# Graph network layer on one core: two-pair broadcast loads, a deeper ring of squares, squares of A one batch further ahead

**Trace summary.** The page is one execution under the profiler, slowest core; times in us unless marked ns, Lnnn a source line. Parts: engine busy times, 40 slices in busy tenths (PEclk is TensorE's granted clock), DMA queues, the critical chain, the costliest instruction groups (busy, mean ns, idle before and its releaser), DMA issues.

```text
span 2919.7 us, 56288 instructions
## 1 busy us (share of the span) xinstructions
PE 2865.9 (98%) x12873; PEld 1819.4 (62%) x12873; DVE 2705.0 (93%) x4624; ACT 2849.2 (98%) x1669; POOL 2517.1 (86%) x1348
## 2 busy tenths in 40 slices
PE   6999999999999999999999999999999999999998
PEld 3655666656666666666666666666666666666665
DVE  4988999989999999999999999999899999999998
ACT  7999999999999999999999999999999999999997
POOL 5878898888898898988888988989889889889887
PEclk8999999999999999999999999999999999999999
DMA  9999999999999999999999999999999999999993
GB/s 256 273 280 269 283 286 288 289 272 296 294 283 293 289 285 287 287 293 282 279 297 289 289 283 290 299 286 289 273 279 292 294 289 290 288 278 298 289 282 139
DMA packets 192677, 822.99 MB, mean 282 GB/s; under 512 B 28688, under 2 KB 61456, under 8 KB 127120
## 3 DMA queue, kind: packets, MB, share of 16 engines
q1 hardware_dynamic: 111376, 556.35, 61.4%
q10 hardware_dynamic: 81280, 266.40, 36.1%
HBM read 814.25 MB, written 8.39 MB: 282 GB/s over the span
## 4 chain that ended last, share of the span: by engine, by line
PE 39%; DMA 32%; POOL 15%; SPq 7%; issue 6%; DVE 1%; POOLq 0%; DVEq 0%; ACT 0%
DMA sq_wide<-squares 27%; PE filt_ps L622 16%; POOL factor L290 13%; PE z_ps L612 12%; PE filt_ps L616 10%; SPq L206 6%; DMA squares<-adj_sq 5%; DVE product L385 1%; POOL rstd L274 0%; POOL x_bd L263 0%; SPq L209 0%; PE filt_ps L630 0%; POOL xc L275 0%; POOL adj_sq L269 0%; DVE yt L393 0%
## 5 line engine op out<-in xcount | busy, mean ns | idle before, releaser
L290 POOL TENSOR_TENSOR factor<-sq_wide,rft 128x1024 f32<-128x1024 f32 x1024 | 2399.4, 2367 | 378.4 <-DMA sq_wide<-squares 313.6
L622 PE MATMUL filt_ps<-h,weights_sb 64*128 64x512 f32 x4096 | 1934.6, 602 | 0.1
L616 PE MATMUL filt_ps<-h,weights_sb 64*128 64x512 f32 x4096 | 1885.1, 595 | 30.1 <-DVE product L385 17.2
L385 DVE SCALAR_TENSOR_TENSOR product<-filt_ps,b_col,factor 128x512 f32<-128x512 f32 x2048 | 1521.0, 743 | 185.0 <-PE filt_ps L622 114.0
L393 DVE TENSOR_REDUCE yt<-product 128x4 f32<-128x512 f32 x2048 | 1382.5, 678 | 1.5 <-issue 1.5
L616 PEld LDWEIGHTS filt_ps<-h,weights_sb 64*128 64x128 f32 x4096 | 746.1, 187 | 572.8 <-issue 408.3
L612 PE MATMUL z_ps<-gauss,weights_sb 64*128 64x512 f32 x4096 | 1095.3, 600 | 1.9 <-ACT soft L525 1.9
L525 ACT ACTIVATE soft<-z_ps,weights_sb 128x2048 f32<-128x2048 f32 x512 | 1028.7, 2009 | 22.5 <-PE z_ps L612 22.0
L533 ACT ACTIVATE h<-soft 128x2048 f32<-128x2048 f32 x512 | 1000.1, 1953 | 9.6 <-PE filt_ps L622 9.6
L612 PEld LDWEIGHTS z_ps<-gauss,weights_sb 64*128 64x128 f32 x4096 | 559.2, 187 | 287.6 <-issue 77.6
L622 PEld LDWEIGHTS filt_ps<-h,weights_sb 64*128 64x128 f32 x4096 | 642.3, 185 | 116.7 <-PE filt_ps L616 0.9
(11 more groups left out here) (40 smaller groups left out, 338.6 us busy)
## 6 DMA issues: line engine op xcount, KB each, us to landing
sq_wide<-squares SPq DMA_DIRECT2D x512, 1024.0 KB, 15.5
dist_wide<-distances ACTq DMA_DIRECT2D x1016, 256.0 KB, 8.8
squares<-adj_sq SPq DMA_DIRECT2D x512, 8.0 KB
x_sb<-x_t SPq DMA_DIRECT2D x64, 64.0 KB, 9.3
adj_sb<-distances SPq DMA_DIRECT2D x64, 64.0 KB, 16.7
out_t<-out_sb SPq DMA_DIRECT2D x64, 64.0 KB, 16.5
dist_wide<-distances SPq DMA_DIRECT2D x8, 256.0 KB, 4.9
weights_sb<-weights SPq DMA_DIRECT2D x1, 545.5 KB, 6.1
```

Of the source, the lines that this page charges most:

```text
L290: nc.gpsimd.tensor_tensor(factor[:, n % R_RING, :, :].rearrange("p u (c j) -> p u c j", c=GROUPS), sq_wide[:, p % RING, :, n % 2, :].rearr ...
L385: nc.vector.scalar_tensor_tensor(out=product[:, c, :], in0=filt_ps[:, c, :], scalar=b2_col[:, 0:1], in1=factor[:, n % R_RING, c % 2, :], o ...
L616: return nc.tensor.matmul(filt_ps[:, c, :], w2_sb[0:M, :], h[0:M, buf, c, :], start=True, stop=False).then_inc(half_done, 1)
L622: return nc.tensor.matmul(filt_ps[:, c, :], w2_sb[M:P, :], h[M:P, buf, c, :], start=False, stop=True).then_inc(filt_ready, 1)
```

**Starting point.**

| | before |
|---|---|
| median of three runs | 2912.71 us (2903.95 to 2931.81) |
| profiled execution, its own time | 2921.78 us |
| its span | 2919.7 us |
| TensorE matmul busy | 2865.9 us (98%) |
| ScalarE busy | 2849.2 us (98%) |
| VectorE busy | 2705.0 us (93%) |
| GpSimd busy | 2517.1 us (86%) |
| bytes moved | 822.99 MB, mean 282 GB/s |

**Reference program.**

```python
offsets = jnp.linspace(0.0, 5.0, 64); width = offsets[1] - offsets[0]
h = jnp.maximum(_layernorm(x, axis=-1), 0.0)
g = jnp.exp(-0.5 / (width * width) * (A[:, :, :, None] - offsets) ** 2)   # b i j 64
f = ssp(jnp.einsum('bijg,fg->bijf', g, W1) + b1)                          # ssp = softplus - ln 2
Wf = (jnp.einsum('bijf,gf->bijg', f, W2) + b2) * A[:, :, :, None]
rf = jnp.einsum('bjd,fd->bjf', h, Wa)
y = jnp.einsum('bjf,bijf->bif', rf, Wf * A[:, :, :, None])                # so A squared weights the filter
y = ssp(y @ Wd1.T + bd1) @ Wd2.T + bd2
return x + y
```

**Modification.** Three things change together. The broadcast loads bring two pairs at once: the distances as 2 transfers of 0.5 MB for two pairs instead of 4 of 0.25 MB (8 KB rows instead of 4 KB), the squares as one of 2 MB instead of two of 1 MB (16 KB rows instead of 8 KB). The ring of squares holds eight pairs instead of four, a whole batch, so that in batch b the squares of b + 1 are loaded at pairs 1, 3, 5 and 7, and all eight pairs of batch 0 are issued at the start. GpSimd squares A of batch b + 2 at its tile 10 instead of that of b + 1 at tile 1, SyncE stores it at pair 6 instead of pair 2, and A and x of b + 2 are loaded at pair 1 instead of pair 0. A branch for large inputs, which is not taken here, has its VectorE steps moved.

```diff
--- before.py
+++ after.py
@@ -13,7 +13,7 @@
 TILES = QUARTERS * QT
 PAIRS = TILES // 2
 CHUNKS = 4
-RING = 4
+RING = 8
 D_RING = 8
 R_RING = 4
 CUTOFF = 5.0
@@ -30,7 +30,7 @@
 
 SLOT_FIRST, SLOT_SECOND = 2, 5
 STEP_STATS, STEP_EXP, STEP_LN = 6, 3, 4
-TILE_X_BD2, TILE_SQUARES, TILE_RSTD, TILE_NORM = 0, 1, 2, 3
+TILE_X_BD2, TILE_SQUARES, TILE_RSTD, TILE_NORM = 0, 10, 2, 3
 SLOTS = 4
 
 
@@ -129,8 +129,9 @@
         flag_set = sem("flag_set")
         adj_squared = sem("adj_squared")
         squares_stored = sem("squares_stored")
-        dist_in = [sem(f"dist_in_{k}") for k in range(D_RING)]
-        sq_in = [sem(f"sq_in_{k}") for k in range(RING)]
+        dist_first = sem("dist_first")
+        dist_in = [sem(f"dist_in_{k}") for k in range(D_RING // 2)]
+        sq_in = [sem(f"sq_in_{k}") for k in range(RING // 2)]
         sq_done = sem("sq_done")
         gauss_done = sem("gauss_done")
         z_ready = sem("z_ready")
@@ -172,10 +173,6 @@
         def slots_before(b):
             return FIRST_SLOTS + SLOTS * b
 
-        def loads_of(b, p, copies, ring):
-
-            return 16 * copies * ((PAIRS // ring) * b + p // ring + 1)
-
         def by_two(b, p):
 
             return (PAIRS // 2) * b + p // 2 + 2
@@ -189,12 +186,17 @@
                 flat = distances[b, :, :, :, :].rearrange("k u t (r e) -> (k u t r) e", e=N)
                 sp.dma_start(adj_sb[:, buf, :], flat).then_inc(batch_in[buf], 16)
 
-            def load_dist(b, p):
-
-                t = 2 * (p % 2)
+            def load_dist(p, landed):
+
                 for u in range(2):
                     sp.dma_start(dist_wide[u * M:(u + 1) * M, p, :, :],
-                                 distances[b, p // 2, u, t:t + 2, :].partition_broadcast(M)).then_inc(dist_in[p], 16)
+                                 distances[0, 0, u, 2 * p:2 * p + 2, :].partition_broadcast(M)).then_inc(landed, 16)
+
+            def load_dist_of_two(p):
+                for u in range(2):
+                    sp.dma_start(dist_wide[u * M:(u + 1) * M, p:p + 2, :, :].rearrange("m p t e -> m (p t e)"),
+                                 distances[0, p // 2, u, :, :].rearrange("t e -> (t e)").partition_broadcast(M)
+                                 ).then_inc(dist_in[p // 2], 16)
 
             def store_squares(b):
                 sp.wait_ge(adj_squared, b + 1)
@@ -205,39 +207,38 @@
                         to = squares[b, 2 * k:2 * k + 2, u, :, :].rearrange("p t (r e) -> p (t r) e", e=N)
                         sp.dma_start(to, rows).then_inc(squares_stored, 16)
 
-            def load_squares(b, p):
-                sp.dma_start(sq_wide[:, p % RING, :, :, :],
-                             squares[b, p, :, :, :].partition_broadcast(P)).then_inc(sq_in[p % RING], 16)
+            def load_squares_of_two(b, p):
+
+                sp.dma_start(sq_wide[:, p:p + 2, :, :, :].rearrange("f p u t e -> f (p u t e)"),
+                             squares[b, p:p + 2, :, :, :].rearrange("p u t e -> (p u t e)").partition_broadcast(P)
+                             ).then_inc(sq_in[p // 2], 16)
 
             def batch(b, odd, following, last):
                 for p in range(PAIRS):
                     g = b * PAIRS + p
-                    if p == 2 and not last:
-                        store_squares(b + 1)
-                    ahead = p + RING
-                    if not last or ahead < PAIRS:
-                        if ahead == PAIRS:
+                    if p % 2 == 1 and not last:
+                        if p == 1:
                             sp.wait_ge(squares_stored, STORES * (b + 2))
                         sp.wait_ge(factor_done, 2 * g + 2)
-                        load_squares(b + ahead // PAIRS, ahead % PAIRS)
-                    if p == 0 and following is not None:
-
-                        sp.wait_ge(centred, b + 1)
-                        sp.wait_ge(adj_squared, b + 1)
+                        load_squares_of_two(b + 1, p - 1)
+                    if p == 1 and following is not None:
+
                         load(following, odd)
+                    if p == 6 and following is not None:
+                        store_squares(following)
 
             sp.sem_inc(out_written, OUT_CREDIT)
-            load_dist(0, 0)
+            load_dist(0, dist_first)
             load(0, 0)
             sp.dma_start(weights_sb[:, :], weights).then_inc(weights_in, 16)
-            load_dist(0, 1)
+            load_dist(1, dist_in[0])
             load(1, 1)
             store_squares(0)
-            load_dist(0, 2)
-            load_dist(0, 3)
+            load_dist_of_two(2)
             sp.wait_ge(squares_stored, STORES)
-            for p in range(RING):
-                load_squares(0, p)
+            for p in range(0, PAIRS, 2):
+                load_squares_of_two(0, p)
+            store_squares(1)
 
             def store(b, count):
                 sp.wait_ge(slot_done, count)
@@ -285,14 +286,14 @@
 
                 t = b * TILES + n
                 p = n // 2
-                pool.wait_ge(sq_in[p % RING], loads_of(b, p, 1, RING))
+                pool.wait_ge(sq_in[p // 2], 16 * (b + 1))
                 pool.wait_ge(filt_taken, TAKEN_CREDIT - 2 * (R_RING - 1) + 2 * t)
                 nc.gpsimd.tensor_tensor(
                     factor[:, n % R_RING, :, :].rearrange("p u (c j) -> p u c j", c=GROUPS),
-                    sq_wide[:, p % RING, :, n % 2, :].rearrange("p u (c j) -> p u c j", c=GROUPS),
+                    sq_wide[:, p, :, n % 2, :].rearrange("p u (c j) -> p u c j", c=GROUPS),
                     rft[:, odd, None, None, :].broadcast_to([P, 2, GROUPS, N]), ALU.mult).then_inc(factor_done, 1)
 
-            def batch(b, odd, last):
+            def batch(b, odd, ahead, last):
 
                 pool.wait_ge(slot_done, slots_before(b))
                 for n in range(TILES):
@@ -301,9 +302,9 @@
                         add_bd2(b, odd)
                     if last:
                         continue
-                    if n == TILE_SQUARES:
-                        pool.wait_ge(batch_in[1 - odd], loads_to(b + 1, 1 - odd))
-                        square_adj(b + 1, 1 - odd, STORES * (b + 1))
+                    if n == TILE_SQUARES and ahead:
+                        pool.wait_ge(batch_in[odd], loads_to(b + 2, odd))
+                        square_adj(b + 2, odd, STORES * (b + 2))
                     if n == TILE_RSTD:
                         centre(b + 1, 1 - odd)
                     if n == TILE_NORM:
@@ -317,11 +318,13 @@
             pool.wait_ge(cleared, 4)
             centre(0, 0)
             normalise(0)
+            pool.wait_ge(batch_in[1], LOADS)
+            square_adj(1, 1, STORES)
             with pool.Fori(0, B - 3, 2) as even:
                 for odd in range(2):
-                    batch(even + odd, odd, False)
-            batch(B - 2, 0, False)
-            batch(B - 1, 1, True)
+                    batch(even + odd, odd, True, False)
+            batch(B - 2, 0, False, False)
+            batch(B - 1, 1, False, True)
 
         @block.vector
         def _(dve):
...
...
@@ -489,15 +492,15 @@
 
         @block.scalar
         def _(act):
-            def load_dist(b, p):
-
-                t = 2 * (p % 2)
+            def load_dist_of_two(b, p):
+
                 for u in range(2):
-                    act.dma_start(dist_wide[u * M:(u + 1) * M, p % D_RING, :, :],
-                                  distances[b, p // 2, u, t:t + 2, :].partition_broadcast(M)).then_inc(dist_in[p % D_RING], 16)
-
-            def first_square(p):
-                act.wait_ge(dist_in[p], loads_of(0, p, 2, D_RING))
+                    act.dma_start(dist_wide[u * M:(u + 1) * M, p:p + 2, :, :].rearrange("m p t e -> m (p t e)"),
+                                  distances[b, p // 2, u, :, :].rearrange("t e -> (t e)").partition_broadcast(M)
+                                  ).then_inc(dist_in[p // 2], 16)
+
+            def first_square(p, landed):
+                act.wait_ge(landed, 32)
                 nc.scalar.activation(sq[:, p, :, :], dist_wide[:, p, :, :], ACT.Square,
                                      bias=offs_col[:, 0:1]).then_inc(sq_done, 1)
 
@@ -507,11 +510,9 @@
 
             def squares_of_two(b, p):
 
-                d = p % D_RING
                 act.wait_ge(gauss_done, by_two(b, p) - 1)
-                act.wait_ge(dist_in[d], loads_of(b, p, 2, D_RING))
-                act.wait_ge(dist_in[d + 1], loads_of(b, p + 1, 2, D_RING))
-                nc.scalar.activation(sq[:, :, :, :], dist_wide[:, d:d + 2, :, :], ACT.Square,
+                act.wait_ge(dist_in[p // 2], 32 * (b + 1))
+                nc.scalar.activation(sq[:, :, :, :], dist_wide[:, p:p + 2, :, :], ACT.Square,
                                      bias=offs_col[:, 0:1]).then_inc(sq_done, 1)
 
             def gaussians_of_two(b, p):
@@ -559,10 +560,10 @@
                     if p % 2 == 1 and follows(p + 3):
```

(21 more changed lines are left out.)

**Outcome.** Slower: a run takes 5.9% more time than it did.

The changed kernel takes 3088.13 us, the median of four runs (3076.03 to 3106.7), against 2917.85 us (2903.95 to 2931.81) for the kernel before: a ratio of 1.0589, 95% interval 1.0513 to 1.0665. The prediction was 2888 us. The profiled execution has a span of 3074.2 us. Every ratio of one kernel's time to another's in this document is taken over fast runs against runs of the kernel before made alongside, so it differs a little from the quotient of two medians that stand here.

A forecast was written before the change was run, and what follows sets the result against it. It took ScalarE's idle time, from late transfers on 97.5% filled engines, as the most to win: 2921.8 us minus 25 (middle), minus about 12 (20 to 200 us), plus about 4 (start), say 2888; 2866 to 2912 in 8 of 10.

The forecast's parts named there:

- the 25 us of waiting that were to vanish in the middle: 100 to 2800 us: ScalarE's 25.3 us idle, 17.5 + 7.8, from late transfers; forecast as minus 25 us.
- 97.5% busy engines: Packets of both queues fill 61.4 + 36.1% of the DMA engines' time; forecast to fall to some 90%.
- the way to the other side: Start or each batch: GpSimd waits at tile 10 for A behind 8 or 2 MB; about 2945 us, slower 0.09.
- The sum: Profiled 2921.8 us, minus 25 in the middle, minus about 12 from 20 to 200 us, plus about 4: 2889, say 2888.
- the term for the start: 20 to 200 us: minus about 12 of the 25 us which 705 matmuls instead of 817 cost.
- The 8 MB backlog at the start: Start: 8 MB of squares hold up batch 1's store and batch 2's A; gain gone if over 30 us.

**Why the prediction was wrong.**

**The main cause.** The distances, loaded by two pairs in rows of 8 KB to one half of the partitions at a time, slow down the transfers as a whole. While the distances' queue and the squares' queue both had packets in flight, they together moved 250 GB/s with this part alone in the kernel and 253 in the changed kernel, against 273 before; and a stretch without waits needs 290 (740 to 920 us). Done alone in the kernel before, this part cost 4.9% (3075.18 us, ratio 1.0492, 1.0398 to 1.0585), and the whole change 5.9% (1.0589); with it alone taken out of the changed kernel, ten runs lay from 2922.77 to 2997.95 us, beside 2930.01 for the kernel before (ratio 1.0128, 1.0074 to 1.0181).

**The step that failed.** The prediction read from the page that the distances cost 1.23 times as much for each byte as the squares, saw that their packets were half as long (4 KB rows against 8), and took the one for the reason of the other: with rows as long as the squares' they would fall from 36% to some 30% of the engines' time. They rose to 1125 us of each engine from 1054, and the 25 us of waiting that were to vanish in the middle became 149.4 us of idle ScalarE. The other difference between the two loads was in the diff all along: a transfer of squares writes to 128 partitions, one of distances to 64. At moments when the squares' queue had nothing in flight, the distances moved at 214 to 232 GB/s with rows of either length, and the squares, when alone, at 373 to 386. With each distances' load turned into one transfer to all 128 partitions (and the second set of distances left out), they moved at 393 GB/s alone, an 8 KB packet took 337 ns instead of 578, and the kernel took 2882.77 us; the same with 4 KB rows took 2884.49 us. The row length, which the prediction had made the cause, made no difference once the halves were gone. This agrees with the Trainium skill, page "SBUF — State Buffer", section "Door 1: The DMA port swizzle", by which partitions 0 to 63 reach only 8 of the 16 ports of SBUF's DMA side and 64 to 127 the other 8. The page's asymptote for 64 partitions is about 218 GB/s; the traces have 214 to 238, so near it and partly above. They show the rate by the number of partitions and not the ports themselves.

**The share of a queue isn't its work.** A packet's time holds more than the moving of its bytes: an 8 KB packet of the distances took 307 ns at the shortest and 578 in the mean beside the squares' queue. So 97.5% busy engines could be read as no more than "full"; the split by queue said nothing about what a byte would cost in another shape. It doesn't even say afterwards which kernel lost. With the four 4 KB-row transfers of two pairs issued together the distances took 1108 us of each engine and the kernel 2901.18 us; with 8 KB rows and the halves issued at alternate pairs they took 1100 us and the kernel 3085.7. The Trainium skill, page "DMA: Bandwidth & Descriptors", section "Rules for kernel authors", says of two transfers to disjoint partition halves that they serialize, and to use one transfer to 128 partitions. The runs agree with that. With one transfer in place of the two, and the second set of distances left out, the kernel with 4 KB rows took 1.5% less time than before (ratio 0.9846); the 8 KB rows cost 4.9% with the halves and nothing without them.

**What the burst had to do with it.** Nothing. The four 0.25 MB transfers of two pairs issued together, with 4 KB rows, gave 2901.18 us (ratio 0.9892, 0.9846 to 0.9938); rows of 8 KB with the two halves issued at alternate pairs, so that no burst was longer than before, gave 3085.7 us (1.0505). Why 8 KB rows to halves are worse than 4 KB rows to halves is only partly shown. Alone, the distances moved at about the same rate with either (224 to 238 GB/s with 4 KB rows, 214 to 235 with 8 KB). The difference lies in the moments when both queues had packets in flight: 273 to 284 GB/s in the three kernels that load halves with 4 KB rows, 246 to 262 in the six that do so with 8 KB rows. Longer rows would keep an engine on one half for longer, which would fit, but no run tested that by itself.

**The rings and the earlier store.** The prediction said that eight buffers and the earlier store would make GpSimd's waits for squares nearly vanish. They did: from 313.6 us to 12.0. But the wait moved: GpSimd stood for 419.8 us before it squared A at tile 10, since A, issued after tile 3, landed 21 us later in the median and tiles 4 to 10 take 16.3 us. This was the way to the other side that the prediction named, a wait for A at tile 10 in each batch, priced at 2945 us, and given with the reason that A stands behind 2 MB. The place was right, and the reason was at best a part. With A put ahead of the 2 MB it landed in 5.0 us and the kernel took 3106.28 us, because the store of the squares now landed late and SyncE waited for it (472.7 us instead of 280.0). With the distances by one pair, A still behind the 2 MB landed in 9.7 us in the profiled run, the fastest of ten. So the A load is mainly where the lack of transfer rate came to light. That the new ring of waits (A, its squares' store, the next A) adds a loss of its own isn't ruled out: with A squared at tile 15 instead of 10, and the distances by two, four runs took 2908.68, 2957.37, 3065.85 and 3133.79 us, and what made the first as fast as the kernel before stays open.

**The squares' part by itself.** With the distances by two, the deeper ring and the earlier store gave back about 3%: 1.0492 without them, 1.0202 (1.0093 to 1.0312) with them when the squares kept their 8 KB rows. The 16 KB rows took it away again (1.0589). With the distances by one pair, ring, store and 16 KB rows together ended at 1.0128, with the runs scattered over 2.6%. Why 16 KB rows cost beside distances by two, with 822 ns against twice 386 ns a packet, stays open; these transfers reach all partitions.

**What held.** No more could be won than ScalarE's idle time, and the 2888 us that the prediction put where the waits end is close to the 2883 us that the kernels without halves reached, with 817 matmuls in 180 us as in the undisturbed windows of before. They reached it by another change than the one predicted, one that leaves the second set of distances out. The sum was that of a kernel whose DMA engines have room; the change took room away. A small slip in it: of the 25.3 us of ScalarE's idle time, 7.1 lie between 100 and 200 us and so count in the term for the start too. The 8 MB backlog at the start was a side issue: from 20 to 200 us TensorE issued 668 matmuls instead of 705, 37 x 180 / 817 = 8 us, of a loss of 170.

**What to carry to other kernels.**

Before the row length of a load is blamed for its rate, compare how many partitions each transfer reaches, and read the rate of each queue at moments when it is alone. A broadcast to one half of the partitions ran alone at 54 to 65% of the rate of one to all of them here, and longer rows beside another queue made the kernel slower, not faster. When a change leaves the DMA engines nearly full and a new wait shows up, put its transfer ahead and see whether the wait goes or moves: here it moved, and the kernel stayed at 3106.28 us. Then compare what the queues move together while both are at work, and not the share of each.

**What the runs showed of the hardware.**

- With no packet of the other queue in flight, broadcasts to 64 partitions moved 214 to 238 GB/s and broadcasts to 128 partitions 345 to 399 GB/s, each with 15 to 16 packets in flight. The shortest 8 KB packets took 307 ns and the shortest 4 KB ones 156 ns in all these kernels.
- With halves, doubling the rows from 4 to 8 KB raised the mean packet from 256 to 578 ns, lowered what both queues moved together from 273 to 250 GB/s and cost 4.9%; with all partitions the packets took 180 and 337 ns, and the time did not differ (2884.49 and 2882.77 us).
- The kernels without halves also repeat best: their four runs lie within 1.4 us, those of the kernel before within 31 us in the same comparison. That full DMA engines are the source of the scatter is likely but not shown.
